# A 16-head attention moved from 64x128 to 64x64 tiles of the TensorE array, with the softmax sums in a bank of their own

**Trace summary.** How to read it: one execution, slowest core, us unless ns; L and a number is a source line. 1 busy time by engine, 2 the same in 40 slices (tenths; PEclk the granted TensorE clock), 3 DMA queues, 4 the chain that set the end, 5 groups by cost and what they waited for, 6 DMA issues and landing times.

```text
span 2339.2 us, 45002 instructions; the slowest of 8 cores (2322.8 to 2339.2 us)
## 1 busy us (share of the span) xinstructions
PE 2160.0 (92%) x15256; PEld 1065.0 (46%) x15256; DVE 1162.0 (50%) x1696; ACT 1415.0 (60%) x1808; POOL 734.2 (31%) x588
## 2 busy tenths in 40 slices
PE   2899899989989999999998999999989699999998
PEld 1455455544434444444444555555544244444443
DVE  4455556764447542423433565656544653243353
ACT  4499898988854443223211998989998554322321
POOL 2555465554312211321236232323201221232122
PEclk9999999999989999999998999999999899999999
DMA  9511213347747640211285111120156664022132
GB/s 225 114 28 38 51 41 76 89 86 152 180 104 200 195 121 29 73 48 44 59 169 118 28 37 40 33 44 22 37 139 217 169 181 120 1 72 68 26 87 81
DMA packets 209307, 213.26 MB, mean 91 GB/s; under 512 B 148801, under 2 KB 158529, under 8 KB 208834
## 3 DMA queue, kind: packets, MB, share of 16 engines
q1 hardware_dynamic: 195026, 176.29, 28.3%
q0 software_dynamic: 13584, 33.57, 8.5%
q10 hardware_dynamic: 480, 0.53, 0.1%
HBM read 128.80 MB, written 50.07 MB: 76 GB/s over the span
## 4 chain that ended last, share of the span: by engine, by line
PE 76%; DVE 6%; DMA 5%; issue 4%; SPq 3%; POOL 2%; ACT 2%; DVEq 0%; ACTq 0%; POOLq 0%
PE ps L397 76%; DMA D<-D 2%; SPq L951 1%; ACT R L1035 1%; DMA R<-x 1%; POOL R L509 1%; SPq L731 1%; DMA vpscr<-R 1%; DVE R L1169 1%; DVE R L1172 1%; DVE R L1173 1%; POOL R L573 1%; DVE nst_b L410 1%; DVE nst_b L411 1%; DMA WVO<-wo 0%
## 5 line engine op out<-in xcount | busy, mean ns | idle before, releaser
L397 PE MATMUL ps<-R 64*128 64x512 bf16 (+2 forms) x9304 | 1535.1, 379 | 43.4 <-DMA R<-R 11.6
L1035 ACT ACTIVATE R<-ps 128x1024 bf16<-128x1024 f32 x1024 | 1001.4, 1024 | 165.1 <-PE ps L397 145.2
L397 PEld LDWEIGHTS ps<-R 64*128 64x128 bf16 (+2 forms) x9304 | 657.8, 96 | 747.0 <-issue 212.0
L397 PE MATMUL ps<-WVO,R 64*128 64x256 bf16 (+3 forms) x2488 | 297.4, 309 | 85.0 <-DMA R<-R 50.1
L397 PE MATMUL ps<-R,WQK 64*128 64x512 bf16 (+1 forms) x2176 | 362.4, 385 | 14.3 <-DVE R L1206 9.5
L509 POOL TENSOR_TENSOR R<-R 128x512 bf16<-128x512 f32 x128 | 180.3, 1428 | 470.7 <-DVE R L1169 469.9
L1221 DVE RECIPROCAL D<-D 128x512 f32<-128x512 f32 x62 | 207.8, 3351 | 192.9 <-DMA D<-D 192.9
L422 ACT ACTIVATE nst_m<-nst_m,sm 128x1 f32<-128x1 f32 x128 | 37.6, 294 | 389.8 <-DVE nst_m L416 389.7
L397 PEld LDWEIGHTS ps<-WVO,R 64*128 64x128 bf16 (+1 forms) x2488 | 163.3, 97 | 209.3 <-issue 117.8
L397 PE MATMUL ps<-R,D 128*128 128x512 bf16 x1024 | 233.1, 381 | 26.6 <-DMA D<-D 16.9
L397 PEld LDWEIGHTS ps<-R,WQK 64*128 64x128 bf16 (+1 forms) x2176 | 133.4, 96 | 144.4 <-issue 29.5
(11 more groups left out here) (113 smaller groups left out, 1262.3 us busy)
## 6 DMA issues: line engine op xcount, KB each, us to landing
R<-x SPq DMA_DIRECT2D x54, 512.0 KB, 5.0
xscr<-R SPq DMA_DIRECT2D x32, 512.0 KB, 3.0
D<-D SPq DMA_DIRECT2D x124, 128.0 KB, 2.3
R<-xscr SPq DMA_DIRECT2D x24, 512.0 KB, 4.4
out<-R SPq DMA_DIRECT2D x24, 512.0 KB, 3.4
R<-R SPq DMA_DIRECT2D x256, 32.0 KB, 1.9
WQK<-x SPq DMA_DIRECT2D x10, 512.0 KB, 5.0
x1scr<-WQK SPq DMA_DIRECT2D x10, 512.0 KB, 5.0
```

Source lines behind the costliest of these rows:

```text
L397: return t.matmul(out, lhsT, rhs, start=start, stop=stop, skip_group_check=True, **kw)
L1035: sc.activation(out=P(n * 16 + kt), in_=PS[kt % 2][:, :], func=AF.Exp, scale=0.125).then_inc(ex.sem, ex.up((seq, n, kt)))
```

**Old kernel.**

| what | before |
|---|---|
| time, median of 3 runs | 2350.58 us (2338.39 to 2525.82) |
| profiled execution, its own time | 2340.84 us |
| its span, slowest core | 2339.2 us |
| TensorE busy, matmuls | 2160.0 us (92%), x15256 |
| VectorE busy | 1162.0 us (50%) |
| ScalarE busy | 1415.0 us (60%) |
| transfers D<-D (the swap) | 124 of 128 KB, 2.3 us median to landing |

**Computes.**

```python
# B = 16 sequences, S = 2048, E = 1024, H = 16 heads, HD = 64
x = x + attn_a(layernorm(x))
x = x + ffn(layernorm(x))
x = x + attn_b(layernorm(x))
x = x + ffn(layernorm(x))

def attn_a(x):
    q, k, v = (x @ w_q.T), (x @ w_k.T), (x @ w_v.T)      # each as (b, s, 16, 64)
    q, k = apply_rope(q), apply_rope(k)
    att = softmax(einsum('bqhd,bkhd->bhqk', q, k) / sqrt(64))
    return einsum('bhqk,bkhd->bqhd', att, v).reshape(b, s, 1024) @ w_o.T
```

**Modification.** Every 64x128 matmul of the first attention becomes two of 64x64, one for each half of the output partitions (`mm_quad`), in scores and fill units alike. In the value product the two column halves are the two heads: the values of both go to one bank, the sums of both to the other, and the two row halves work on different banks. The block `vals` picks 64 columns of values or of ones. Bank 4 copied out is thus both heads' values and bank 5 their sums on the same partitions; the two transfers are gone, the reciprocal is taken in place, and one product of 128 partitions replaces two of 64. Matmuls of full height (the units ahead of step 0, the FFN, the second attention) stay as they are.

```diff
-        def vones(h, kt, rows, first):
-            o = ((h // 4) % 2) * 7168 + kt * 448 + (h % 4) * 128 - (0 if first else 64)
-            return R2[rows, o:o + 128]
+        def vals(h, kt, rows, ones):
+            o = ((h // 4) % 2) * 7168 + kt * 448 + (64 if ones else (h % 4) * 128)
+            return R2[rows, o:o + 64]
...
+        def mm_quad(t, out, lhsT, rhs, start, stop, row):
+            for col in (0, 64):
+                r = mm(t, out[col:col + 64, :], lhsT[:, col:col + 64], rhs, start, stop, tile_position=(row, col))
+            return r
...
-        def sp_swap(sy, seq, n):
-            sy.wait_ge(drn.sem, drn.at((seq, n)))
-            if n:
-                sy.wait_ge(y_done.sem, y_done.at((seq, n - 1)))
-            c4, c5, sw = cbuf(n)
-            sy.dma_start(out=sw[0:64, :], in_=c4[64:128, :]).then_inc(swp.sem, swp.up((seq, n, 0)))
-            sy.dma_start(out=sw[64:128, :], in_=c5[0:64, :]).then_inc(swp.sem, swp.up((seq, n, 1)))
...
         def dve_recip(v, seq, n):
-            v.wait_ge(swp.sem, swp.at((seq, n, 1)))
-            sw = cbuf(n)[2]
-            v.reciprocal(out=sw, in_=sw).then_inc(rcp.sem, rcp.up((seq, n)))
+            v.wait_ge(drn.sem, drn.at((seq, n)))
+            c5 = cbuf(n)[1]
+            v.reciprocal(out=c5, in_=c5).then_inc(rcp.sem, rcp.up((seq, n)))
...
-            v.tensor_tensor(out=qy(p, LO, s * 512, (s + 1) * 512), in0=c4[0:64, :], in1=sw[0:64, :], op=ALU.mult)
-            v.tensor_tensor(out=qy(p, HI, s * 512, (s + 1) * 512), in0=c5[64:128, :], in1=sw[64:128, :],
+            v.tensor_tensor(out=qy(p, ALLR, s * 512, (s + 1) * 512), in0=c4, in1=c5,
                             op=ALU.mult).then_inc(y_done.sem, y_done.up((seq, n)))
...
             for rows, k in ((LO, half), (HI, 1 - half)):
                 w, x = unit_ops(seq, i, k, c, rows)
-                r = mm(t, bank(banks[k])[:, 0:cols], w, x, p == 0, half == 1 and c == 7,
-                       tile_position=(rows.start, 0))
+                r = mm_quad(t, bank(banks[k])[:, 0:cols], w, x, p == 0, half == 1 and c == 7, rows.start)
...
-            for rows, hd in ((LO, swapped), (HI, 1 - swapped)):
-                r = mm(t, bank(4 + hd), vones(2 * pr + hd, kt, rows, hd == 0), pt[rows, hd * 512:(hd + 1) * 512],
-                       i == 0, i == 31, tile_position=(rows.start, 0))
+            for rows, sums in ((LO, swapped), (HI, 1 - swapped)):
+                for hd in (0, 1):
+                    out = bank(4 + sums)[hd * 64:(hd + 1) * 64, :]
+                    r = mm(t, out, vals(2 * pr + hd, kt, rows, sums), pt[rows, hd * 512:(hd + 1) * 512],
+                           i == 0, i == 31, tile_position=(rows.start, hd * 64))
...
                 for rows, hd in ((LO, 0), (HI, 1)):
-                    r = mm(t, ps[:, hd * 512:(hd + 1) * 512], kbuf(g, pr % 2, rows, kt * 128, (kt + 1) * 128),
-                           qy(pr, rows, s * 512, (s + 1) * 512), True, True, tile_position=(rows.start, 0))
+                    r = mm_quad(t, ps[:, hd * 512:(hd + 1) * 512], kbuf(g, pr % 2, rows, kt * 128, (kt + 1) * 128),
+                                qy(pr, rows, s * 512, (s + 1) * 512), True, True, rows.start)
```

More of the change, by code:

```diff
@@ L364, in build_nc @@
         adma = [dsig("a_dma0"), dsig("a_dma1")]
-        swp = dsig("swap")
         xs_ld = dsig("xs_ld")
@@ L760, in sp_a @@
             for n in range(NSTEP):
-                if n:
-                    sp_swap(sy, seq, n - 1)
                 if seq == 0:
@@ L809, in sp_a @@
                         sp_load_f(sy, seq, t)
-            sp_swap(sy, seq, NSTEP - 1)
             sp_unit_out(sy, steps[NSTEP - 1][1])
@@ L1218, in dve_recip @@
         def dve_recip(v, seq, n):
-            v.wait_ge(swp.sem, swp.at((seq, n, 1)))
-            sw = cbuf(n)[2]
-            v.reciprocal(out=sw, in_=sw).then_inc(rcp.sem, rcp.up((seq, n)))
+            v.wait_ge(drn.sem, drn.at((seq, n)))
+            c5 = cbuf(n)[1]
+            v.reciprocal(out=c5, in_=c5).then_inc(rcp.sem, rcp.up((seq, n)))
         def dve_y(v, seq, n):
             p, s = step_pair(n), step_stripe(n)
-            c4, c5, sw = cbuf(n)
+            c4, c5, _ = cbuf(n)
             v.wait_ge(rcp.sem, rcp.at((seq, n)))
-            v.tensor_tensor(out=qy(p, LO, s * 512, (s + 1) * 512), in0=c4[0:64, :], in1=sw[0:64, :], op=ALU.mult)
-            v.tensor_tensor(out=qy(p, HI, s * 512, (s + 1) * 512), in0=c5[64:128, :], in1=sw[64:128, :],
+            v.tensor_tensor(out=qy(p, ALLR, s * 512, (s + 1) * 512), in0=c4, in1=c5,
                             op=ALU.mult).then_inc(y_done.sem, y_done.up((seq, n)))
```

**Outcome.** The edit saved 0.57% of the run time.

The changed kernel takes 2329.23 us in the median of 9 runs (lowest 2325.78), the kernel before 2344.07 us in 9 runs made beside them (lowest 2331.05). The ratio is 0.9943, with a 95% interval of 0.9915 to 0.9971: about 13 us less, a small gain clear of the noise. Some executions of every kernel had one die at a lower clock and took longer; the ratios, and what is compared further down, leave them out.

A forecast was written before the change was run, and what follows sets the result against it. The prediction took TensorE's stream of concurrent row-tile pairs to bound the attention stages. From 2350 us it took off 35 for waits, then added 49 for loads and 22 for overhead: 2386 us, range 2315 to 2520 us.

The forecast's parts named there:

- the strongest to the other side: In the first attention, quads flow as fast as pairs, loads of different tiles overlap, only the waits go; then 2315 us.
- 71 us for the tiles: Forecast cost of 64x64 tiles in the first attention: 49 us for loads beside 256-column quads, 22 us for 512-column overhead.
- The pace of TensorE's stream: In the two attention stages TensorE, 92 to 96% busy, mostly sets the time; a 512-column pair takes 224 ns.
- The waits that the transfers caused: TensorE's waits for VectorE's rotary and copy work behind the swap transfers would go: about 35 us saved.
- the 12.0 us at the end of the second sequence: TensorE's wait there was put down to the last swap; 7 of the 12 us were counted as saved.
- The loads beside 256 columns: Four 64x64 loads, 188 ns, would not fit beside a 256-column quad: +64 ns on each of 768, 49 us.
- The overhead of a 512-column pair doubled: The 11 ns over 213 ns doubles on 4272 quads: 47 us, some 25 hidden by exponentials or waits, so +22 us.
- 124 ns for a 256-column pair: Estimated present time of a 256-column pair, from some 386 us of matmuls less 1520 pairs at 224 ns, over 368.

**Why the prediction was wrong.**

The forecast was 2386 us, 36 us above the 2350 us that it took for the time before; the kernel came out at 2329 us, about 13 us below the kernel before, which nine runs put at 2344 us. The bounds of the range, 2315 to 2520 us, held the number; the direction was missed. Closest to what happened was the way that the forecast named as the strongest to the other side: quads as fast as pairs, loads that overlap, and only the waits gone. (A pair is two 64x128 matmuls that run at once, a quad four of 64x64 that do the same work.)

The main cause of the outcome is that two effects of opposite sign came with the change, and the forecast had the smaller one far too large. With only the transfers taken out and the 64x128 pairs kept (a kernel that leaves out bringing the sums to their values), it runs at 0.9824 of the time before (0.9790 to 0.9858), 41 us less. With only the tiles changed and the transfers kept it runs at 1.0105 (1.0058 to 1.0153), 25 us more, where the forecast had 71 us for the tiles. The sum of the two, 0.9929, lies inside the interval of the whole change, 0.9915 to 0.9971.

**The pace of TensorE's stream.** That the attention stages are TensorE's, with pairs of 512 columns at 216 to 225 ns, held: with the transfers out TensorE is busy 299.82 of the 300 us from 1300 to 1600 us. The forecast read 92 to 96% busy for each 100 us of the kernel before; from 1300 to 1400 us it is 98%.

**The waits that the transfers caused.** The forecast counted about 35 us; 41 us were gained. The mechanism was as described: VectorE waited for the transfer, took the reciprocal, and only then the rotary products (which turn the projected queries and keys) that free the banks for which TensorE waits. In the second sequence TensorE's waits for VectorE fell from 12.4 us to 0.7 us (mean of the cores), with the transfers out alone as with the whole change. With the transfers out alone the stages gained about 6 us each beyond the waits, while their granted clock rose from 0.973 and 0.987 to 0.980 and 0.995 of 2.4 GHz; the forecast had no term for that. One row was misread: the 12.0 us at the end of the second sequence, released by a transfer D<-D, were read as the last swap. The chain of waits shows them behind a transposing transfer of the next stage's normalised rows, which uses the same tensor. The wait is 8.1 us after the change, 3.9 us less and not the 7 of the forecast; the two swap issues (0.47 and 0.57 us in the chain) no longer stand in that queue.

**The loads beside 256 columns: +49 us forecast, nothing measured.** This is the step that failed and turned the sign. The forecast took half of a 94 ns load for each 64x64 tile and laid four end to end. A load of 64x64 has a mean of 105 ns, not 47, but 16 of them start and end within 0.58 us, 36 ns a load, so they overlap one another, and a 256-column quad takes 110 ns, as a pair does. The Trainium skill, "TensorE: Matmul & The Clock Gate", section "The mechanism", says that a load overlaps with matmuls under way only when the row group differs. This case differs, and the measurement decides: in the kernel before three pairs of 512 columns take 0.65 us, 216 ns each, of which 213 ns are the columns at 2.4 GHz in both halves of the rows at once, so no time is left in which a load would have its own rows to itself. The forecast's 124 ns for a 256-column pair were too many as well: it was what its subtraction left over, and the timeline has four such pairs in 0.44 us.

**The overhead of a 512-column pair doubled: +22 us forecast, about 8 measured.** Steps in which TensorE had no wait (a step is one pair of heads and one stripe of queries) went from 16.02 to 16.14 us between two copies of the values' bank, with 80 pairs or quads in each: 1.5 ns a quad or about 8 us over the 64 steps.

**What the forecast did not have: holes in the instruction stream.** About 11 us (mean of the cores) of TensorE's time within the stages went into waits that the profile puts down to "issue", in which TensorE waited for nothing that it shows; the trace before has 0.1 us of them. With each matmul split along its moving columns instead, still in 64x128 tiles and with the transfers kept, the same holes appear, 12.4 us in the two stages, and the ratio is 1.0094 (1.0057 to 1.0131), equal to that of the tiles alone. So the count of instructions for a given work is the cause, not the tile. The packets of the instruction queue grew from 134 to 212 in both, and after the change 95 of the 96 holes of the 8 cores end 1.2 to 1.7 us after such a packet has landed, one that came later than most (8.6 us after the one ahead, against 6.2 us): the holes are late instructions. Why these packets came late is open, and it was not tried to bring them earlier. Against the kernel with the transfers out, the whole change has stages 29.4 us longer: 10.9 us of holes, 3.0 us more of waits for VectorE, about 8 us of slower quads. The remaining 7 us are not split up; each hole is longer than its idle time, as the matmul ahead of it still counts as busy while no new one starts (at 1766.26 us twelve matmuls, 0.65 us of work, are followed by the next at 1767.89 us with 0.79 us counted as idle).

Without the term for the loads the forecast's sum would have been 35 us less and 22 us more, 13 us less in all, which is the difference measured. That would have been luck: the transfers gave 41 us for 35, the slower quads took 8 us for 22, and the holes took 11 us for which it had nothing.

**Why the tiles are 64x64 throughout.** With the fill units alone put back to 64x128 pairs and the rest of the change kept, the holes vanish and the time is 2468 us, over 5% more than before: a full step takes 18.98 us instead of 16.14 us and changes the tile shape 26 times, 109 ns for each change. The Trainium skill, "TensorEngine Tiling (Array Packing)", section "Key Properties", states that changing the tiling mode drains the engine; this trace agrees, with 0.34 us for one quad and a change where the quad alone takes 216 ns.

**What to carry to other kernels.**

Splitting a matmul that already shares the array cost little in the array itself, as all tiles ran at once (1.5 ns a quad); count instructions per microsecond too, and look for waits that the profile puts down to issue and for the packets of the instruction queue just ahead of their ends. Keep one tile shape through a stream: a change of shape costs as much as a small matmul, and a table that alternates will make dozens in a step. A transfer that sits between two pieces of an in-order engine is priced by who waits for the work behind it, and here that part alone was worth three times what the whole change brought: by these numbers, an estimate, 28 us (41 less 13) would be left for a layout that drops the transfers without twice the instructions.

**What the runs showed of the hardware.**

- Four 64x64 tiles of 512 columns run in 216 ns, as two 64x128 tiles do to within 2 ns, and with 256 columns in 110 ns; four matmuls and four loads were issued in that time.
- Four 64x128 loads fit beside two pairs of 128 columns, 110 ns in all, though one load has a mean of 96 ns.
- A change between 64x64 and 64x128 tiles cost 109 ns (2.84 us for 26 of them).
- At twice the instructions for the same work (some 40 matmuls and loads per microsecond, 640 in 16.14 us) TensorE's stream had 9 to 17 holes of 0.2 to 3.0 us in the stages of each of the 8 cores, many at nearly the same times; at half of that, and at the 27 per microsecond of the kernel with its fill units at 64x128, none over 0.2 us.
- After the change 95 of 96 such holes ended 1.2 to 1.7 us after a 16 KB packet of the instruction queue had landed.
